# First attention: the denominators' inverses move from VectorE to GpSimd

## The diff under test

GpSimd gets a new function, `inverses`: it adds the carried sums to the denominators, raises them to the power -1, copies the result to bf16 and subtracts that copy to get the second part. VectorE keeps the scan and the scaled maximum, and no longer does the add, the reciprocal and the split. The factor 0.5 goes into the selection matrix. TensorE now waits for GpSimd's semaphore `g_hl`; VectorE waits for it before it overwrites the carried sums of the next step. On GpSimd the function stands between the two roots and the stores and loads of a step.

```diff
-        "c_headsel": np.ascontiguousarray(pick.transpose(2, 1, 0).reshape(16, 1024)).astype(bfdt),
+        "c_headsel": (0.5 * pick.transpose(2, 1, 0).reshape(16, 1024)).astype(bfdt),
...
+        def inverses(gg):
+            sb, den, rcd = g["sb"], g["den"], g["rcd"]
+            e.wait_ge(S["v_zd"], 2 * gg + 2)
+            e.tensor_tensor(out=den[:], in0=den[:], in1=sb[:, 0:256], op=Alu.add).then_inc(S["g_own"], 1)
+            e.wait_ge(S["g_own"], 3 * gg + 1)
+            e.tensor_tensor(out=rcd[:], in0=den[:], in1=cst[0:16, 7:8].to_broadcast([16, 256]),
+                            op=Alu.pow).then_inc(S["g_own"], 1)
+            e.wait_ge(S["g_own"], 3 * gg + 2)
+            if gg:
+                e.wait_ge(S["p_rb"], 4 * gg)
+            e.tensor_copy(out=g["rhi"][:], in_=rcd[:]).then_inc(S["g_own"], 1)
+            e.wait_ge(S["g_own"], 3 * gg + 3)
+            e.tensor_tensor(out=g["rlo"][:], in0=rcd[:], in1=g["rhi"][:], op=Alu.subtract).then_inc(S["g_hl"], 1)
+
         for gg in range(8):
             if gg < 7:
                 a_root(e, 2 * gg + 2)
                 a_root(e, 2 * gg + 3)
+            inverses(gg)
...
         def inverse_rows(gg, j):
             q = 4 * gg + j
             if j == 0:
-                e.wait_ge(S["v_hl"], gg + 1)
+                e.wait_ge(S["g_hl"], gg + 1)
...
         def denominators(gg):
-            sb, den, rcd = g["sb"], g["den"], g["rcd"]
+            sb, den = g["sb"], g["den"]
             if gg:
+                e.wait_ge(S["g_hl"], gg)
                 step(e.tensor_copy(out=sb[:, 0:1], in_=sb[:, 256:257]))
                 after()
             e.wait_ge(S["p_z"], gg + 1)
-            step(e.tensor_tensor_scan(out=sb[:, 1:257], data0=decr[:, 0:1].to_broadcast([16, 256]),
-                                      data1=pb[3][0:16, 0:256], initial=sb[:, 0:1], op0=Alu.mult, op1=Alu.add))
+            e.tensor_tensor_scan(out=sb[:, 1:257], data0=decr[:, 0:1].to_broadcast([16, 256]),
+                                 data1=pb[3][0:16, 0:256], initial=sb[:, 0:1], op0=Alu.mult,
+                                 op1=Alu.add).then_inc(S["v_zd"], 1)
             e.tensor_scalar(out=den[:], in0=pb[3][0:16, 0:256], scalar1=decr[:, 1:2], scalar2=1e-6, op0=Alu.mult,
                             op1=Alu.max).then_inc(S["v_zd"], 1)
-            after()
-            e.wait_ge(S["v_zd"], gg + 1)
-            step(e.tensor_tensor(out=den[:], in0=den[:], in1=sb[:, 0:256], op=Alu.add))
-            after()
-            step(e.reciprocal(out=rcd[:], in_=den[:]))
-            after()
-            if gg:
-                e.wait_ge(S["p_rb"], 4 * gg)
-            step(e.tensor_scalar(out=g["rhi"][:], in0=rcd[:], scalar1=0.5, scalar2=None, op0=Alu.mult))
-            after()
-            e.scalar_tensor_tensor(out=g["rlo"][:], in0=rcd[:], scalar=0.5, in1=g["rhi"][:], op0=Alu.mult,
-                                   op1=Alu.subtract).then_inc(S["v_hl"], 1)
```

More of the change, by code:

```diff
@@ L125 @@
         "d_wk", "d_wv", "d_wr", "d_wo", "d_bw",
-        "v_cst", "a_wq", "v_wsum", "p_wsum", "v_wscale", "v_q8", "a_q8", "a_lw", "a_dec",
+        "v_cst", "a_wq", "v_wsum", "p_wsum", "v_wscale", "v_q8", "a_q8", "a_dec",
         "v_avar", "g_astd", "v_aln", "a_aln", "p_axt", "a_axt", "v_xc", "v_dif", "a_pk", "a_pv", "a_pr",
-        "v_mk", "v_mv", "v_mr", "p_k", "p_v", "p_r", "a_ek", "a_th", "v_p", "p_z", "v_zd", "v_hl", "p_rb", "v_w",
+        "v_mk", "v_mv", "v_mr", "p_k", "p_v", "p_r", "a_ek", "a_th", "v_p", "p_z", "v_zd", "g_own", "g_hl", "p_rb", "v_w",
         "v_g", "p_wo", "v_res", "v_own", "v_ready",
@@ L601, in wsum @@
             e.wait_ge(S["v_wsum"], w + 1)
-            e.wait_ge(S["v_zd"], w + 4)
+            e.wait_ge(S["v_zd"], 2 * w + 8)
             e.matmul(pb[3][:, 256 + w:257 + w], g["onesw"][:], fc[:, 32 + w:33 + w], start=True,
@@ L628, in head_sums @@
             if gg:
-                e.wait_ge(S["v_zd"], gg)
+                e.wait_ge(S["v_zd"], 2 * gg)
             if gg == 0:
@@ L1039, in attn_a_scalar @@
         e.activation(dec[:, 16:24], dec[:, 0:8], Act.Exp)
-        e.activation(decr[:, 2:3], decr[:, 0:1], Act.Exp).then_inc(S["a_lw"], 1)
-        e.wait_ge(S["a_lw"], 1)
+        e.activation(decr[:, 2:3], decr[:, 0:1], Act.Exp).then_inc(S["a_dec"], 1)
+        e.wait_ge(S["a_dec"], 1)
         e.activation(dec[:, 0:8], dec[:, 16:24], Act.Exp, scale=-1.0)
@@ L1340, in gate @@
                                    in1=pn[:, o:o + 512], op0=Alu.add, op1=Alu.mult).then_inc(S["v_g"], 1)
-        for i, v in enumerate((C16, -C16, 0.5, -0.5, C32, NEGLNM, -C32)):
+        for i, v in enumerate((C16, -C16, 0.5, -0.5, C32, NEGLNM, -C32, -1.0)):
             e.memset(cst[:, i:i + 1], v)
@@ L1355, in attn_a_vector @@
         mix(0, g["xk"], "a_pk", "v_mk")
-        e.wait_ge(S["a_dec"], 1)
+        e.wait_ge(S["a_dec"], 2)
         for gg in range(8):
```

## What the kernel has to compute

```python
def step(carry, kv):
    sa, sb = carry
    kt, vt = kv
    eu = jnp.exp(u + kt)
    num = sa + eu * vt
    den = sb + jnp.maximum(eu.sum(-1, keepdims=True), 1e-06)
    ek = jnp.exp(kt)
    new_sa = ew * sa + ek * vt
    new_sb = ew * sb + ek.sum(-1, keepdims=True)
    return ((new_sa, new_sb), num / den)
...
r = jax.nn.sigmoid((x * mix_r + x_prev * (1.0 - mix_r)) @ Wr.T)
return r * wkv @ Wo.T
```

## Baseline

| | before |
|---|---|
| time, median of 3 runs | 1661.63 us (1661.13 to 1663.43) |
| profiled execution, span of the slowest core | 1669.0 us (other cores from 1648.1) |
| busy, share of that span: PE / DVE / ACT / POOL | 90% / 71% / 57% / 14% |
| stretch 258 to 301 us, 43 us long, busy: PE / DVE / ACT / POOL | 34.79 / 39.53 / 36.24 / 3.78 us |
| stretch 172 to 215 us, 43 us long, busy: PE / DVE / ACT / POOL | 36.08 / 31.30 / 35.09 / 2.74 us |

### Profiler output for the unedited kernel

The page is one execution under the profiler, slowest core; times in us unless marked ns, Lnnn a source line. Parts: engine busy times, 40 slices in busy tenths (PEclk is TensorE's granted clock), DMA queues, the critical chain, the costliest instruction groups (busy, mean ns, idle before and its releaser), DMA issues.

```text
span 1669.0 us, 27935 instructions; the slowest of 8 cores (1648.1 to 1669.0 us)
## 1 busy us (share of the span) xinstructions
PE 1506.5 (90%) x9237; PEld 826.5 (50%) x9268; DVE 1182.1 (71%) x2113; ACT 957.8 (57%) x1304; POOL 242.0 (14%) x272
## 2 busy tenths in 40 slices
PE   2788878876999999999998899989799999999999
PEld 2565556553344444444456566656444444444444
DVE  3676789987768777878755566655767777777774
ACT  4588878777655555555536444444346464646453
POOL 1010000001112121212101111101211212121210
PEclk9898888777899999999999999999899999999999
DMA  9999686564155555553355665554633434343423
GB/s 175 237 285 316 227 259 199 181 220 152 32 114 108 120 108 120 108 121 82 72 138 104 127 127 127 127 127 113 161 88 70 101 70 102 70 101 70 101 39 101
DMA packets 292718, 221.28 MB, mean 133 GB/s; under 512 B 240464, under 2 KB 240720, under 8 KB 292576
## 3 DMA queue, kind: packets, MB, share of 16 engines
q1 hardware_dynamic: 280352, 190.65, 44.5%
q0 software_dynamic: 12224, 28.84, 8.6%
HBM read 147.09 MB, written 31.46 MB: 107 GB/s over the span
## 4 chain that ended last, share of the span: by engine, by line
PE 69%; DVE 8%; ACT 8%; DMA 7%; issue 6%; SPq 0%; POOL 0%; DVEq 0%; ACTq 0%; POOLq 0%
PE pb L724 25%; PE pb L745 18%; PE pb L798 6%; PE pbf L745 6%; PE pb L667 2%; DMA w<-w_t 2%; DMA warena<-wr_t 2%; PE pbf L838 2%; PE pb L838 2%; PE pb L822 2%; PE pbf L854 1%; ACT w L970 1%; DMA kf<-kfT 1%; PE pb L854 1%; ACT kfT L1159 1%
## 5 line engine op out<-in xcount | busy, mean ns | idle before, releaser
L724 PE MATMUL pb<-w,xqT 128*128 128x512 fp8e4 x2048 | 454.1, 383 | 7.4 <-DVE hbuf L1482 4.9
L745 PE MATMUL pb<-w,hqT 128*128 128x512 fp8e4 x1504 | 408.6, 382 | 0.0
L724 PEld LDWEIGHTS pb<-w,xqT 128*128 128x128 bf16 x2048 | 199.7, 98 | 259.2 <-issue 41.1
L1104 ACT ACTIVATE hbuf<-hbuf 128x1024 f32<-128x1024 f32 x128 | 135.2, 1056 | 296.6 <-DVE hbuf L1482 292.6
L745 PEld LDWEIGHTS pb<-w,hqT 128*128 128x128 bf16 x1504 | 147.7, 98 | 180.0 <-issue 9.8
L745 PE MATMUL pbf<-w,hqT 128*128 128x512 fp8e4 x480 | 182.1, 379 | 0.0
L1098 ACT ACTIVATE hq<-hq,cst 128x1024 bf16<-128x1024 f16 x128 | 136.5, 1137 | 65.6 <-DVE hq L1515 65.6
L1109 ACT ACTIVATE sqjunk<-hbuf 128x1024 fp8e4<-128x1024 f32 x128 | 135.3, 1057 | 11.7
L1482 DVE SCALAR_TENSOR_TENSOR hbuf<-pb,fx,b1r 128x512 f32<-128x512 f32 x128 | 94.2, 747 | 60.2 <-PE pb L724 57.6
L1482 DVE SCALAR_TENSOR_TENSOR hbuf<-pb,warena 128x512 f32<-128x512 f32 x128 | 94.0, 747 | 52.2 <-PE pb L724 49.4
L798 PE MATMUL pb<-xnT,warena 128*128 128x256 bf16 x1024 | 120.2, 278 | 2.7 <-DVE am L1586 2.6
(11 more groups left out here) (235 smaller groups left out, 2312.2 us busy)
## 6 DMA issues: line engine op xcount, KB each, us to landing
w<-w_t SPq DMA_DIRECT2D x32, 1024.0 KB, 18.7
xt<-r_hbm SPq DMA_DIRECT2D x52, 512.0 KB, 4.7
w<-w_t SPq DMA_DIRECT2D x30, 512.0 KB, 9.0
stage<-w_t SPq DMA_DIRECT2D x28, 512.0 KB, 7.5
r_hbm<-xt SPq DMA_DIRECT2D x24, 512.0 KB, 3.2
y<-xt SPq DMA_DIRECT2D x15, 512.0 KB, 3.2
r_hbm<-xt POOLq DMA_DIRECT2D x8, 512.0 KB, 7.1
xt<-x POOLq DMA_DIRECT2D x8, 512.0 KB, 10.2
```

The lines of the kernel that those rows point to most:

```text
L724: m = e.matmul(pb[cb % 4][:], xqT[n % 2][:, 128 * ic:128 * ic + 128], W8[:, 4096 * cb + 512 * ic:4096 * cb + 512 * ic + 512], start=(ic == ...
L745: m = e.matmul(m2_bank(n, oh), hqT[:, 128 * hc:128 * hc + 128], W8[:, o:o + 512], start=(hc == 0), stop=(hc == 31))
L1104: e.activation(hj, hj, Act.Gelu).then_inc(S["a_gl"], 1)
```

## Expected

VectorE was taken to set the pace in the middle steps, TensorE following. An 11 us chain lost 13 us in three steps and 8 in four, some 4 hidden: plus 17 us, forecast 1679 us, range 1652 to 1718.

## Timing with the edit

New time over old: 1.165, so slower.

The changed kernel takes 1936.38 us (median of 4 runs) against 1661.38 us for the kernel before: a ratio of 1.165, 95% interval 1.164 to 1.167. That is 275 us slower, far above the top of the forecast range (1718 us).

A forecast was written before the change was run, and what follows sets the result against it.

The forecast's parts named there:

- the size of the power: GpSimd's power of the 16x256 denominators: between 2.3 and 700 ns a column, taken as 8 us, an estimate.
- the three plain operations: Add, copy and subtraction of 16x256 in GpSimd's chain: estimated at 1 us each, beside the power, chain 11 us.
- slack and break-even: Denominators to TensorE's first use: 6.6 us in a VectorE-bound step, about 8.9 us earlier; chain time beyond that is lost.
- its sum for seven steps: Three VectorE-bound steps lose 4.4 us each, 13 us; four others lose 2.1 us each, 8 us.
- the first step: First step, where TensorE already waited 4.2 us for the inverses: adds little, as weights come next.
- 4 us hidden in this way: Of the steps' losses, some 4 us hides behind weight loads.
- a cheap power: Whole GpSimd chain under 6.6 us: three steps gain about 3 us each, time 1653 us; chance of faster 0.28.

## Looking back

### Why the prediction was wrong: right rule, wrong price of the power

**Main cause.** The 275 us come from one instruction: GpSimd's elementwise power of the 16x256 denominators, 41.14 us in each of eight steps, in a place where TensorE and VectorE soon have nothing else to do. With that one operation code turned into a multiplication (0.60 us, inverses left out, all hand-overs kept), the kernel took 1655.66 us, 0.3% less than before.

**The step that failed: the size of the power.** The prediction bounded a power column between 2.3 ns (the rate of a GpSimd add) and 0.70 us (the whole time of a one-column power), took about the middle on a ratio scale, 8 us for 256 columns, and so a chain of 11 us. Measured were 41.14 us for the power and 43.4 us for the chain; the three plain operations, put at 1 us each, took 0.72, 0.39 and 0.66 us. Its own bounds ran from 1.3 to 178 us for the power (256 columns at 2.3 ns make 0.6 us, and 1.3 us only with the 0.70 us of a one-column power added); the range it gave, up to 1718 us, let in only a power of some 13 us by its own sum. A one-column row can't say what of it is start and what is price by the column: a kernel that raised 128 of the 256 columns paid 20.74 us a step, and with the 41.14 us of 256 columns the line is 0.34 us plus 0.159 us a column, which makes 0.50 us of a one-column power, near the 0.55 us that most of the one-column powers took (the mean of 0.70 us holds three of 1.0 to 1.4 us). So most of the one-column time was start, yet the third that was not is 70 times the add's 2.3 ns.

**The step that held: slack and break-even.** It said that TensorE uses the inverses 6.6 us after the denominators in a VectorE-bound step and 8.9 us in an earlier one, and that whatever the chain takes beyond that is lost. With the measured chain its sum for seven steps reads 3 x (43.4 - 6.6) + 4 x (43.4 - 8.9) = 248 us. TensorE's longer wait in the first step adds some 40 us, so 289 us stand against 275 measured. The traces show where the rest is: from the denominators to their first use the eight steps took 58.7 us before and 351.2 us after, 292.5 us more, and about 19 us of this came back between a first use and the next denominators. In the first step it was 10 us; there the kernel before has loads of weights on its chain of waits, up to 70.6 us. The prediction had 4 us hidden in this way. Two shorter chains show the same bound. With a power on a scratch tile of 128x32 in the chain, so that TensorE first used the parts 8.2 us after the denominators, the kernel was 0.26% slower than before (0.17 to 0.36%); with the multiplication, a chain of 3.4 us, it was 0.3% faster (0.2 to 0.4%).

The 6.6 us are the break-even, though, and not the time in which TensorE has other work. In the kernel before TensorE spends 2.75 us of them waiting for VectorE's residual adds (`xt`), which stand behind the inversion in VectorE's order; in the changed kernel the adds come first and the same matmuls wait for nothing. These are the matmuls in step 5, before and after:

```profile
277.02 2.58 PE L622 MATMUL pb<-xv,warena 128*128 128x256 bf16 x16 [2.75 <-DVE xt L1280]
```

```profile
439.12 1.91 PE L637 MATMUL pb<-xv,warena 128*128 128x256 bf16 x16
```

So TensorE was ready for the inverses 2.7 us after the denominators (43.88 us less the 41.16 us of waiting): by these rows a first use between 2.7 and 6.6 us still gains, and less the later it comes.

**A smaller miss: the first step.** The prediction let it add little, as weight loads come next. In the kernel before TensorE did wait another 2.51 us for weights right behind the inverses, but that covers only so much: with a chain of 43 us TensorE waited 44.6 us for the inverses there, where it had waited 4.2 us.

**The rival that it named, a cheap power: half the gain that was forecast.** A chain under 6.6 us was to gain about 3 us in each of three steps, 1653 us. The kernel with the multiplication took 1655.66 us against 1660.29 us on the same chip, a gain of 4.6 us, about half of that, and the condition is one that the power does not meet. In the profiled executions the three steps did come near the forecast: from the denominators to their first use they took 4.00, 3.93 and 3.94 us instead of 6.28, 6.59 and 6.28. Where the rest of the gain went is not shown.

**What was not the cause.** The crossing to GpSimd and its queue were not: with the add and the reciprocal back on VectorE and the split still on GpSimd the kernel took 1658.0 us, 0.9976 of the time before (0.9948 to 1.0004), and on the changed kernel's chain of waits through the first attention no DMA transfer takes longer than 4.47 us, while the eight powers are on it in full. Nor is there a sign that other engines slowed the power: the eight of them took 41.14 to 41.39 us.

**Columns, partitions and engines.** A power on 128 partitions x 32 columns took 5.43 us, for as many elements as the 41.14 us of 16x256, so a 16-partition tile is paid for by its full row of columns. The Trainium skill, "GPSIMD Engine Reference", section 2.1 (Instruction dispatch), says that core k of GpSimd works on its own 16 partitions; the two runs agree with that. The add of 16x256 took 0.72 us on GpSimd and 0.41 us on VectorE, 1.7 times. The Trainium skill, section 4.1 (Engine selection) of the same page, advises VectorE for elementwise add, multiply and maximum, as GpSimd is some 2 times slower on two inputs; for the add this trace agrees. The power is far from that ratio: 41.14 us against 1.74 us for VectorE's reciprocal is 24 times.

### What to carry to other kernels

Before a function moves to an idle engine, price it there in the very shape, as a fixed part and a part by the column: a one-column row gives neither, and an add's rate says nothing of a power's. A move to an idle engine pays only as long as the new chain ends before the consumer would have used the result anyway, which the trace of the kernel before shows (here 6.3 to 9.3 us from the denominators to their first use in all steps but the first, where it was 3.5 us). If two rows leave a factor of a hundred open in the term that decides, the range has to be as wide as that factor makes it.

### What the runs showed of the hardware that was not expected

- GpSimd's f32 power costs 0.34 us plus 0.159 us a column, on 16 partitions as on 128 (41.14 us for 16x256, 20.74 us for 16x128, 5.43 us for 128x32). A multiplication of 16x256 takes 0.60 us.
- TensorE works at a lower clock after such a wait, but in this step that is no new cost. In step 5 of the changed kernel the granted clock was 1.00 before the wait, 0.54 (close to the lower level, 1.2 of 2.4 GHz) while TensorE was idle, 0.64 in the next 6 us of work and 1.00 in the 7 us behind them. In the kernel before the clock was 0.61 and then 0.76 in the two stretches behind TensorE's wait of 2.75 us at this place. With the multiplication, where TensorE waited 1.11 us for the inverses, it was 1.00 in both (277 to 282 and 282 to 288 us). The windows of the changed kernel before, in and after the wait, and then the two of the kernel before (length, busy us of PE, PEld, DVE, ACT and POOL with counts, granted clock, DMA share, GB/s):

```profile
438.00:442.00 4.00, 3.03 (x36) 2.56 (x33) 3.90 (x7) 3.02 (x4) 3.42 (x2) 1.00 0.53 191
442.00:482.00 40.00, 0.00 (x0) 0.00 (x0) 0.74 (x1) 10.35 (x10) 39.66 (x4) 0.54 0.09 26
482.00:488.00 6.00, 5.82 (x35) 4.20 (x36) 4.25 (x8) 0.60 (x1) 2.02 (x4) 0.64 0.58 185
488.00:495.00 7.00, 7.00 (x62) 5.35 (x61) 6.26 (x9) 3.65 (x9) 0.00 (x0) 1.00 0.88 254
```

```profile
277.00:282.00 5.00, 4.98 (x28) 3.22 (x29) 4.65 (x7) 4.91 (x6) 1.11 (x2) 0.61 0.54 204
282.00:288.00 6.00, 6.00 (x42) 4.40 (x41) 5.69 (x9) 5.92 (x6) 1.07 (x2) 0.76 0.82 176
```

- Little went on beside the wait: in the 40 us of that wait VectorE was busy for 0.74 us, ScalarE for 10.35 us, and the DMA engines for 9%.
